# Placing ScalarE's three late z copies behind the conversions of units 5, 6 and 7 in a graph layer with seven-product aggregation

## The chip, the cores and the metric

The kernel runs on one core of one Trainium2 chip. The metric is the device time of one execution in microseconds (us), as the median of several runs; lower is better. Three runs of the kernel before gave 291.36, 293.23 and 296.22 us, so its time is 293.23 us. One further execution was recorded by the hardware profiler, and all stretches and durations below are of that one.

## The reference

The layer aggregates the rows of `x` over a 4096 x 4096 adjacency matrix, mixes them with the node's own features, and normalises the sum:

```
mask = (adj > 0).astype(x.dtype)
deg = jnp.sum(mask, axis=1, keepdims=True)
agg = mask @ x / jnp.maximum(deg, 1.0)
self_f = x @ W_self + b_self
nb_f = agg @ W_nb + b_nb
out = relu(concatenate([self_f, nb_f], axis=-1) @ W_comb + b_comb)
return layernorm(x + out)
```

`x` is 4096 x 256 in f32, `adj` is int32 (64 MB), the weights are 256 x 256 and 512 x 256.

## The kernel before

**The arithmetic.** The weights are folded first: `ws` is W_self times the upper half of W_comb, `wn` is W_nb times the lower half. What a node contributes by itself, `z = x @ ws + bias`, is made once for all 4096 rows, in 16 steps called pairs here (pair m covers two tiles of 128 rows, `z_pair(m)`, L705 to L718: 4 f32 matmuls, which the profile lists as 8). The large product `mask @ x` is made with seven products of half-size blocks instead of eight (Q4, Q2, Q1, Q5, Q7, Q3, Q6, in this order, one PSUM bank each). Its stationary operands, sums and differences of blocks of `x` split into two f16 parts, stay in `st`; its moving operands are combinations of adjacency blocks as 8-bit values in `ring`.

**The staging.** There are four groups g of output columns, and in each eight units u of two adjacency blocks, so 32 units v = 8g + u and 64 blocks n = 2v, 2v + 1. A block passes five stations:

- SP's queue loads it as int32, 1 MB, into one of three buffers `adj_sb` (L238). Load n waits until the conversion of block n - 3 is done (`conv_done`).
- ScalarE converts it to 8-bit values in `ring` (L292, one instruction for each block, `convert_half`). `ring` has four slots of one unit; the first conversion of unit v waits until TensorE has finished unit v - 4 (`unit_done`, or `q_done` for a group's last unit).
- VectorE derives the remaining operands of the unit (`operands(v)`, L472 to L488; the last, L488, gives `d_ready`).
- TensorE multiplies: `unit(g, u)`, 7 products of 4 matmuls, 28 in all (L723), and for a group's last unit (u = 7) product by product, each one ending with `q_done`. Behind the first of them come the 8 small matmuls that count neighbours (`degrees`, L760).
- At the end of a group ScalarE copies the banks Q4, Q1 and Q5 to SBUF (L326, `copies(g)`) and VectorE combines the seven banks in `posts_first` (L507, L509, L510, L513), `posts_second` (L519, L521, L522) and `post_last` (L528). The next group's first unit may write a bank only when its last reader is done (`wait_bank`): Q7 after L519, Q3 after L522, Q6 after L528.

Within group 0 each unit also needs its part of `st`: VectorE makes sums (L439 to L445, `combine`), ScalarE rounds them to f16 (`split_hi(u)`: L301 for the diagonal blocks, L303 for the sums), and VectorE makes the remainder (`split_lo`, L451, L456). `combine(u)` for u above 4 waits for both parts of unit u - 1.

**The pairs around the change.** Thirteen pairs (0 to 12) are made ahead of unit 0, in the six banks that the products do not use yet. The last three, 13, 14 and 15, all use the one bank `aux`, and TensorE has them between units: pair 13 behind unit 3, pair 14 behind unit 4, pair 15 behind unit 5 (L806, L807). ScalarE copies each of them from `aux` to `z` (`copy_z(m)`, L319), so pair 14 waits for the copy of pair 13 and pair 15 for that of pair 14 (`z_copied`, L709, L710). The degree matmuls, also in `aux`, wait for the copy of pair 15. A copy itself waits until its pair is done (`z_done`).

**What sets the order.** Each engine runs its own list, in the order in which the code writes it; nothing is scheduled. ScalarE's list for group 0 is L361 to L377; there `copy_z(13)` stands behind the conversions of unit 7, `copy_z(14)` behind those of unit 8, and `copy_z(15)` behind those of unit 9, then come the three copies of L326. VectorE's list at the end of group 0 is: operands(7), count(0), operands(8), invert_deg(0), posts_first(0), operands(9), posts_second(0), post_last(0) (L668 to L681). On SP's queue only the loads of adjacency blocks are left by then.

Of the kernel before, what the change touches and what calls it, by code (L numbers as in the profile page):

```python
# [33 lines left out]
AHEAD = 13  # L34
# [25 lines left out]
def gnn_layer(nc, adj_t, x_rows, x_t, w_nb, w_self, b_cols, b_comb, out):  # L60
    with ExitStack() as ctx:
# [139 lines left out]
        def z_tile(m):  # L201
            return KP * chunk[m // 2][0] + T * chunk[m // 2][1] + 2 * (m % 2)
# [12 lines left out]
        def z_bank(m):  # L215
            return q[(m + 2) % 6] if m < AHEAD else aux
# [59 lines left out]
        def _(act):  # L276
# [18 lines left out]
            def convert(v):  # L295
                convert_half(v, 0)
                convert_half(v, 1)
# [16 lines left out]
            def copy_z(m):  # L314
                act.wait_ge(z_done, m + 1)
                if m == AHEAD:
                    act.wait_ge(hi_ready, 8)
                    act.wait_ge(lo_ready, 12)
                nc.scalar.activation(z[:, z_tile(m):z_tile(m) + 2, :], z_bank(m)[:].rearrange("p (a n) -> p a n", a=2),  # L319
                                     ACT.Copy).then_inc(z_copied, 1)  # L320
# [49 lines left out]
            for u in range(2, U):  # L370
                split_hi(u)
                convert(u)
            copy_z(13)
            convert(U)
            copy_z(14)
            convert(U + 1)
            copy_z(15)  # L377
            for g in range(G):
                if g > 0:
                    for u in range(2, U):  # L380
# [507 lines left out]
```

## Time and profile before

| | |
|---|---|
| median of three runs | 293.23 us (291.36 to 296.22) |
| the profiled execution | 290.88 us |
| its span, first to last instruction | 289.1 us |
| TensorE busy | 263.7 us, 91% of the span |
| VectorE busy | 214.7 us, 74% |
| ScalarE busy | 180.3 us, 62% |
| DMA | 81.09 MB, mean 280 GB/s |
| granted TensorE clock, mean over the span | 0.973 of full |

The profiled execution takes 290.88 us; 1.8 us of it lie around the span. A timeline row gives the start, the time from the first start to the last end, the engine, the source line, what is written and read with its shape, and the number of instructions; in brackets stands the idle time of the engine before it and what ended that. PE is TensorE, ACT is ScalarE, DVE is VectorE, SPq is the queue of SyncE that issues DMAs. The end of a matmul is modelled, so a row's time includes a tail (0.17 us) that overlaps the next row; the chain of waits lists the same work without it.

### The profile page before, as it was taken

How to read it: one execution, taken by the hardware profiler on the slowest of the kernel's cores; microseconds unless marked ns; L12 is line 12 of the kernel's file. 1: busy time of each engine (PE TensorE's matmuls, PEld its weight loads, DVE VectorE, ACT ScalarE, POOL GpSimd, SP SyncE). 2: the span in 40 equal slices, each digit the busy share in tenths (PEclk: the TensorE clock that was granted, in tenths of full speed). 3: DMA queues.
4: the chain of work that ended last, by engine and by line, in shares of the span. 5: the costliest groups of instructions: out<-in, count | busy, mean ns of one | idle time of the engine just before them, and what ended most of it. 6: DMA issues, size and time to landing. Idle time of an engine off the chain costs nothing.

```text
span 289.1 us, 3393 instructions
## 1 busy us (share of the span) xinstructions
PE 263.7 (91%) x1219; PEld 144.2 (50%) x1219; DVE 214.7 (74%) x481; ACT 180.3 (62%) x155; POOL 0.7 (0%) x6
## 2 busy tenths in 40 slices
PE   7998999996099999999999999999999998999950
PEld 4786844452055445555544455554444554544640
DVE  1079899999970397599988646898785569893694
ACT  2474999977856377655567866655787656516023
POOL 0000000000000000000000000000000000000000
PEclk9999999999579999999999999999999999999996
DMA  7999999986796569999776899998749997001113
GB/s 267 413 415 418 417 376 337 366 298 284 291 352 235 202 190 402 330 333 339 294 258 254 290 357 374 362 367 311 282 202 317 355 350 282 5 2 74 73 37 109
DMA packets 13697, 81.09 MB, mean 280 GB/s; under 512 B 1648, under 2 KB 2032, under 8 KB 5488
## 3 DMA queue, kind: packets, MB, share of 16 engines
q1 hardware_dynamic: 11952, 76.68, 71.2%
q10 hardware_dynamic: 1728, 4.20, 3.7%
q8 instruction: 9, 0.15, 0.2%
q14 instruction: 8, 0.07, 0.1%
HBM read 76.68 MB, written 4.19 MB: 280 GB/s over the span
## 4 chain that ended last, share of the span: by engine, by line
PE 59%; DVE 24%; ACT 6%; DMA 5%; issue 4%; ACTq 0%; DVEq 0%
PE q L723 44%; PE aux L767 5%; DMA adj_sb<-adj_t 5%; DVE st L456 4%; ACT ring L292 3%; DVE ring L483 3%; PE q L767 2%; DVE st L451 2%; PE q L716 2%; PE aux L716 2%; DVE acc L472 2%; DVE acc L481 2%; ACT z L330 1%; DVE z L415 1%; PE aux L701 1%
## 5 line engine op out<-in xcount | busy, mean ns | idle before, releaser
L723 PE MATMUL q<-ring,st 128*128 128x512 fp8e3 x896 | 197.3, 379 | 1.9 <-DVE ring L488 1.8
L292 ACT ACTIVATE ring<-adj_sb,step_bias 128x2048 uint8<-128x2048 int32 x64 | 126.3, 1997 | 51.6 <-DMA adj_sb<-adj_t 35.5
L723 PEld LDWEIGHTS q<-ring,st 128*128 128x128 f16 x896 | 87.1, 98 | 106.2 <-DVE ring L488 2.7
L472 DVE TENSOR_TENSOR acc<-acc,ring 128x1024 uint16<-128x1024 uint16 x28 | 19.2, 687 | 24.2 <-ACT ring L292 24.2
L483 DVE TENSOR_TENSOR ring<-ring 128x768 int32<-128x768 int32 x32 | 30.4, 951 | 0.1
L488 DVE TENSOR_TENSOR ring<-ring,neg 128x512 int32<-128x512 int32 x32 | 22.1, 692 | 3.4
L716 PE MATMUL q<-ws,scratch 128*128 128x256 f32 x104 | 23.1, 381 | 0.7 <-ACT ws L354 0.7
L767 PE MATMUL aux<-wn,scratch 128*128 128x256 f32 x96 | 23.0, 382 | 0.3 <-DVE z L537 0.3
L716 PEld LDWEIGHTS q<-ws,scratch 128*128 128x128 f32 x104 | 19.6, 190 | 3.7 <-ACT ws L354 1.1
L767 PEld LDWEIGHTS aux<-wn,scratch 128*128 128x128 f32 x96 | 18.0, 190 | 4.8 <-DVE z L537 1.7
L326 ACT ACTIVATE scratch<-q 128x512 f32<-128x512 f32 x12 | 7.1, 593 | 19.8 <-PE q L723 19.8
L481 DVE TENSOR_TENSOR acc<-acc,ring 128x1024 uint16<-128x1024 uint16 x28 | 19.2, 684 | 0.0
L716 PE MATMUL aux<-ws,scratch 128*128 128x256 f32 x24 | 7.5, 469 | 9.4 <-ACT z L319 9.4
L330 ACT ACTIVATE z<-z,shift,r 128x256 f32<-128x256 f32 x24 | 12.4, 589 | 1.6 <-ACT z L330 1.6
L552 DVE BATCH_NORM_STATS2 stats<-z 128x6 f32<-128x256 f32 x32 | 12.0, 418 | 0.5
L545 DVE SCALAR_TENSOR_TENSOR z<-z,x_flat 128x512 f32<-128x512 f32 x16 | 11.0, 686 | 0.1
L716 PEld LDWEIGHTS aux<-ws,scratch 128*128 128x128 f32 x24 | 5.6, 237 | 11.0 <-issue 9.9
L340 ACT ACTIVATE std<-mv,eps 128x2 f32<-128x2 f32 x4 | 1.2, 296 | 14.8 <-DVE mv L555 14.8
L537 DVE SCALAR_TENSOR_TENSOR z<-aux,rdeg,z 128x256 f32<-128x256 f32 x24 | 10.4, 476 | 0.0
L310 ACT ACTIVATE adj_sb<-x_flat 128x1024 f32<-128x1024 f32 x8 | 8.4, 1051 | 1.8 <-DMA x_flat<-x_rows 1.6
L303 ACT ACTIVATE st<-comb,scale 128x1280 f16<-128x1280 f32 x5 | 6.8, 1357 | 4.2 <-DVE comb L445 4.2
L499 DVE TENSOR_SCALAR deg<-aux,scale 128x8 f32<-128x8 f32 x4 | 0.9, 220 | 11.3 <-PE aux L760 11.3
(91 smaller groups left out, 168.6 us busy)
## 6 DMA issues: line engine op xcount, KB each, us to landing
adj_sb<-adj_t SPq DMA_DIRECT2D x64, 1024.0 KB, 6.9
scratch<-x_t SPq DMA_DIRECT2D x8, 512.0 KB, 7.4
x_flat<-x_rows SPq DMA_DIRECT2D x8, 512.0 KB, 8.5
out<-z ACTq DMA_DIRECT2D x6, 512.0 KB, 2.6
out<-z ACTq DMA_DIRECT2D x3, 256.0 KB, 2.0
ring<-w_self SPq DMA_DIRECT2D x1, 512.0 KB, 3.7
ring<-w_nb SPq DMA_DIRECT2D x1, 512.0 KB, 5.7
bc<-b_comb ACTq DMA_DIRECT2D x1, 128.0 KB, 5.1
```

Of the source, the lines that this page charges most:

```text
L292: nc.scalar.activation(ring[:, v % SLOTS, k, 0:4, :], adj_sb[:, n % ADJ, :, :], ACT.Sigmoid, bias=step_bias[:], scale=STEP).then_inc(conv_ ...
L330: nc.scalar.activation(z[:, tile, :], z[:, tile, :], ACT.Identity, bias=shift[:, i:i + 1], scale=r[:, 3, i:i + 1]).then_inc(o_ready, 1)
L456: nc.vector.scalar_tensor_tensor(out=st[:, u, 1, 0:5, :, :], in0=sums(u), scalar=scale[:], in1=st[:, u, 0, 0:5, :, :], op0=ALU.mult, op1=A ...
L472: nc.vector.tensor_tensor(lanes, lanes, slot[:, :, 2:4, :].bitcast(U16), ALU.add).then_inc(summed, 1)
L481: nc.vector.tensor_tensor(lanes, lanes, slot[:, :, 0:2, :].bitcast(U16), ALU.add).then_inc(summed, 1)
L483: nc.vector.tensor_tensor(slot[:, :, 4:7, :].bitcast(I32), slot[:, :, 0:3, :].bitcast(I32), slot[:, :, NEG22, :].bitcast(I32).unsqueeze(2) ...
L488: nc.vector.tensor_tensor(slot[:, :, 1:3, :].bitcast(I32), slot[:, :, 1:3, :].bitcast(I32), neg11[:].bitcast(I32).unsqueeze(2).to_broadcas ...
L545: nc.vector.scalar_tensor_tensor(out=z[:, at:at + 2, :], in0=z[:, at:at + 2, :], scalar=0.0, in1=x_sb[:, j // 2, tile:tile + 2, :], op0=AL ...
L552: nc.vector.bn_stats(stats[:, 2 * j + i, :], z[:, tile0(g, j) + i, :]).then_inc(stats_ready, 1)
L716: last = nc.tensor.matmul(z_bank(m)[:, i * D:(i + 1) * D], xt[:, c % XT, at:at + P], ws[:, k, :], start=(k == 0), stop=(k == KD - 1))
L723: last = nc.tensor.matmul(q[j][:], st[:, u, part, LEFT[j], k, :], ring[:, (U * g + u) % SLOTS, k, RIGHT[j], :].bitcast(F8), start=(u == 0 ...
L767: last = nc.tensor.matmul(bank[:, i * D:(i + 1) * D], c_t[:, c, j // 2, at:at + P], wn[:, c, :], start=(c == 0 and i == 0), stop=(c == KD ...
```

## The change

ScalarE's copies of pairs 13, 14 and 15 are placed behind the conversions of units 5, 6 and 7, each ahead of the next unit's `split_hi`, instead of behind those of units 7, 8 and 9. Nothing else differs: the same instructions with the same waits, on all engines.

```diff
             for u in range(2, U):
                 split_hi(u)
                 convert(u)
-            copy_z(13)
+                if u >= 5:
+                    copy_z(AHEAD + u - 5)
             convert(U)
-            copy_z(14)
             convert(U + 1)
-            copy_z(15)
```

ScalarE's list before, from the conversions of unit 5 (the first two rows) to those of unit 6 and the split of unit 7:

```order
L292 ACTIVATE ring<-adj_sb,step_bias 128x2048 [waits unit_done,adj_landed1]
L292 ACTIVATE ring<-adj_sb,step_bias 128x2048 [waits adj_landed2]
L301 ACTIVATE st<-x_flat,scale 128x512 [waits scale_ready]
L303 ACTIVATE st<-comb,scale 128x1280 [waits comb_ready]
L292 ACTIVATE ring<-adj_sb,step_bias 128x2048 [waits unit_done,adj_landed0]
L292 ACTIVATE ring<-adj_sb,step_bias 128x2048 [waits adj_landed1]
L301 ACTIVATE st<-x_flat,scale 128x512 [waits scale_ready]
```

The same place of the changed kernel:

```order
L292 ACTIVATE ring<-adj_sb,step_bias 128x2048 [waits unit_done,adj_landed1]
L292 ACTIVATE ring<-adj_sb,step_bias 128x2048 [waits adj_landed2]
L319 ACTIVATE z<-aux 128x512 [waits lo_ready,hi_ready,z_done]
L301 ACTIVATE st<-x_flat,scale 128x512 [waits scale_ready]
L303 ACTIVATE st<-comb,scale 128x1280 [waits comb_ready]
L292 ACTIVATE ring<-adj_sb,step_bias 128x2048 [waits unit_done,adj_landed0]
L292 ACTIVATE ring<-adj_sb,step_bias 128x2048 [waits adj_landed1]
L319 ACTIVATE z<-aux 128x512 [waits z_done]
L301 ACTIVATE st<-x_flat,scale 128x512 [waits scale_ready]
```

A copy of L319 now stands between the conversions of a unit and the next unit's split; the first is that of pair 13, the second that of pair 14.

ScalarE's list before, from the conversions of unit 7 (the first two rows) to the end of group 0, where L326 are the copies of three product banks:

```order
L292 ACTIVATE ring<-adj_sb,step_bias 128x2048 [waits unit_done,adj_landed2]
L292 ACTIVATE ring<-adj_sb,step_bias 128x2048 [waits adj_landed0]
L319 ACTIVATE z<-aux 128x512 [waits lo_ready,hi_ready,z_done]
L292 ACTIVATE ring<-adj_sb,step_bias 128x2048 [waits unit_done,adj_landed1]
L292 ACTIVATE ring<-adj_sb,step_bias 128x2048 [waits adj_landed2]
L319 ACTIVATE z<-aux 128x512 [waits z_done]
L292 ACTIVATE ring<-adj_sb,step_bias 128x2048 [waits unit_done,adj_landed0]
L292 ACTIVATE ring<-adj_sb,step_bias 128x2048 [waits adj_landed1]
L319 ACTIVATE z<-aux 128x512 [waits z_done]
L326 ACTIVATE scratch<-q 128x512 [waits q_done] x3
```

The same place of the changed kernel:

```order
L292 ACTIVATE ring<-adj_sb,step_bias 128x2048 [waits unit_done,adj_landed2]
L292 ACTIVATE ring<-adj_sb,step_bias 128x2048 [waits adj_landed0]
L319 ACTIVATE z<-aux 128x512 [waits z_done]
L292 ACTIVATE ring<-adj_sb,step_bias 128x2048 [waits unit_done,adj_landed1]
L292 ACTIVATE ring<-adj_sb,step_bias 128x2048 [waits adj_landed2]
L292 ACTIVATE ring<-adj_sb,step_bias 128x2048 [waits unit_done,adj_landed0]
L292 ACTIVATE ring<-adj_sb,step_bias 128x2048 [waits adj_landed1]
L326 ACTIVATE scratch<-q 128x512 [waits q_done] x3
```

Behind the conversions of unit 7 stands now the copy of pair 15; the four conversions of units 8 and 9 follow without a copy between them, and the three bank copies stand right behind them.

## Rows read from the trace of the kernel before

**Rows 1.** The page's first part: busy time and share of TensorE.

```profile
PE 263.7 (91%) x1219; PEld 144.2 (50%) x1219; DVE 214.7 (74%) x481; ACT 180.3 (62%) x155; POOL 0.7 (0%) x6
```

**Rows 2.** Chain of waits, 66 to 112 us: start, us, what.

```profile
74.41 3.88 ACT ring L292 x2
...
82.65 6.04 PE q L723 x28
88.69 1.73 PE aux L716 x8
```

**Rows 3.** Timeline of TensorE, 60 to 250 us.

```profile
61.59 1.89 PE L716 MATMUL aux<-ws,scratch 128*128 128x256 f32 x8
63.31 6.21 PE L723 MATMUL q<-ring,st 128*128 128x512 fp8e3 x28
78.92 3.73 PE L716 MATMUL aux<-ws,scratch 128*128 128x256 f32 x8 [9.40 <-ACT z L319]
...
97.37 17.71 PE L723 MATMUL q<-ring,st 128*128 128x512 fp8e3 x80
...
245.53 2.76 PE L723 MATMUL q<-ring,st 128*128 128x512 fp8e3 x12 [1.28 <-DVE ring L488]
```

**Rows 4.** Timeline of ScalarE, 59 to 139 us.

```profile
59.84 3.88 ACT L292 ACTIVATE ring<-adj_sb,step_bias 128x2048 uint8<-128x2048 int32 x2
...
65.86 1.36 ACT L303 ACTIVATE st<-comb,scale 128x1280 f16<-128x1280 f32 x1 [1.53 <-DVE comb L445]
67.12 3.88 ACT L292 ACTIVATE ring<-adj_sb,step_bias 128x2048 uint8<-128x2048 int32 x2
...
81.32 2.00 ACT L292 ACTIVATE ring<-adj_sb,step_bias 128x2048 uint8<-128x2048 int32 x1 [0.65 <-DMA adj_sb<-adj_t]
88.79 3.90 ACT L292 ACTIVATE ring<-adj_sb,step_bias 128x2048 uint8<-128x2048 int32 x2 [4.99 <-PE q L723]
97.36 0.60 ACT L326 ACTIVATE scratch<-q 128x512 f32<-128x512 f32 x1 [4.20 <-PE q L723]
...
138.48 3.90 ACT L292 ACTIVATE ring<-adj_sb,step_bias 128x2048 uint8<-128x2048 int32 x2 [3.26 <-PE q L723]
```

**Rows 5.** Windows 69.52 to 82.51 and 280 to 282 us: TensorE busy, clock (PEclk), DMA share.

```profile
69.52:72.27 2.75, 0.00 (x0) 0.00 (x0) 2.62 (x4) 2.10 (x2) 0.00 (x0) 1.00 0.56 214
72.27:78.92 6.65, 0.00 (x1) 0.04 (x1) 6.54 (x12) 5.78 (x5) 0.00 (x0) 0.50 0.76 278
78.92:82.51 3.59, 3.59 (x9) 2.69 (x10) 3.22 (x7) 2.94 (x2) 0.00 (x0) 0.50 1.02 408
...
280.00:282.00 2.00, 0.00 (x0) 0.00 (x0) 1.97 (x8) 0.74 (x3) 0.00 (x0) 1.00 0.30 114
```

**Rows 6.** Timeline of VectorE, 68 to 108 us: L488 of units 5 and 7, the bank combinations.

```profile
68.40 0.69 DVE L488 TENSOR_TENSOR ring<-ring,neg 128x512 int32<-128x512 int32 x1
...
81.22 0.69 DVE L488 TENSOR_TENSOR ring<-ring,neg 128x512 int32<-128x512 int32 x1
...
99.92 0.69 DVE L509 TENSOR_TENSOR scratch<-q,scratch 128x512 f32<-128x512 f32 x1 [0.81 <-ACT scratch L326]
...
105.19 0.68 DVE L519 TENSOR_TENSOR scratch<-scratch,q 128x512 f32<-128x512 f32 x1
...
107.18 0.69 DVE L528 TENSOR_TENSOR scratch<-scratch,q 128x512 f32<-128x512 f32 x1
```

**Rows 7.** Source line L238: the one load issued from 80 to 82 us; then all 64.

```profile
L238 SPq DMA_DIRECT2D adj_sb<-adj_t x1: 327/327/327, 80.7 to 80.7; - x1
DMA to landing us min/median/max: 7.0/7.0/7.0
...
DMA to landing us min/median/max: 4.7/6.9/10.3
```

**Rows 8.** Timeline of ScalarE, 220 to 250 us: first and last of nine conversions.

```profile
221.63 2.00 ACT L292 ACTIVATE ring<-adj_sb,step_bias 128x2048 uint8<-128x2048 int32 x1 [1.33 <-DMA adj_sb<-adj_t]
...
246.78 2.00 ACT L292 ACTIVATE ring<-adj_sb,step_bias 128x2048 uint8<-128x2048 int32 x1 [0.43 <-DMA adj_sb<-adj_t]
```

## The prediction

> **What bounds the kernel now.** I read the page first: TensorE is busy for 91% of the span [rows 1], so only its idle time and its slow stretches can be won. Next the chain of waits around the change: it leads from the two conversions of unit 7 (74.41, 3.88 us) over the z copy to pair 14 and on to unit 5's products [rows 2]. The timeline of TensorE has the price: unit 4 ends at 63.31 + 6.21 = 69.52, and pair 14 starts at 78.92 after 9.40 us idle, put down to ScalarE's L319, the copy of pair 13 [rows 3]. Pair 13 itself had ended at 61.59 + 1.89 = 63.48 [rows 3]: its copy stood behind other work for 14 us. The windows show a second cost: the granted clock is 1.00 for the first 2.75 us of the pause, 0.50 (the 1.2 GHz level) from 72.27 to 82.51, so pair 14 runs at half speed [rows 5]: 3.73 us [rows 3] against 1.73 for pair 15 [rows 2]. Nothing else on TensorE in the middle of the run is of this size; the longest other pause behind it is 1.28 us [rows 3].
>
> **The copies, part by part.** No instruction is added or removed. Three copies of about 0.6 us (the bank copy of the same shape takes 0.60 [rows 4]) move forward on ScalarE.
>
> Copy 13 comes behind unit 5's conversions, which end at 59.84 + 3.88 = 63.72 [rows 4], when pair 13 is done: it runs to 64.3. Next come L301 and L303; L303 was idle for 1.53 us until VectorE's sums, at 65.86 [rows 4], which covers the 0.6 us. VectorE's sums for the unit wait only for the split before it, so nothing on VectorE moves. Cost 0; without this cover it would be 0.6 us on the conversions.
>
> TensorE then starts pair 14 behind unit 4. It ends at 69.52 + 1.73 = 71.25 instead of 82.65 [rows 2, 3]: **11.40 us earlier** (9.40 of pause, 2.00 of clock). Its other condition, the last of eight x_t chunks, is a load issued ahead of the block loads; no row has this engine waiting for it, so I take it as landed.
>
> Copy 14 comes behind unit 6's conversions, which end at 67.12 + 3.88 = 71.00 [rows 4]. It waits 0.3 us for pair 14 and ends near 71.9. The 1.53 us idle ahead of L303 is there a second time, in unit 7, so cost 0 again. Unit 5's operands are ready at 68.40 + 0.69 = 69.09 [rows 6], so unit 5 takes 71.25 to 77.29 (6.04 for 28 matmuls [rows 2]) and pair 15 follows to 79.02, its copy condition long met.
>
> Copy 15 comes behind unit 7's conversions, which end at 78.29 [rows 2]. It waits for pair 15, from 78.29 to 79.1, and ends at 79.65. Behind it in ScalarE's list stand the conversions of units 8 and 9 and the bank copies; behind the conversions stand SP's loads. The first conversion of unit 8 ended at 81.32 - 0.65 = 80.67 before [rows 4]; it ends now near 81.55, 0.9 us later. The second waited for its load until 81.32 [rows 4], so it slips only to 83.5 against 83.32. Unit 8's operands follow 0.2 us later than before and are not needed before 91 us.
>
> TensorE: unit 6 from 79.02 to 85.06, then unit 7, whose operands are ready at 81.22 + 0.69 = 81.91 [rows 6]. All is 11.40 us earlier, so the second product of unit 7, at 97.37 before [rows 3], starts at 85.97, and with 24 matmuls of 6.04 / 28 = 0.216 us the group ends near 91.3.
>
> **What gives part of it back.** In the old run this point was far behind ScalarE: unit 9's conversions waited 4.99 us for TensorE (88.79) and the bank copy 4.20 us (97.36) [rows 4]. Now TensorE is ahead. The bank copies stand behind both conversions of unit 9, and the second of these needs load 19. It was issued at 80.7, behind the first conversion of unit 8, and landed 7.0 us later, at 87.7 [rows 7]; its issue slips by 0.9. Call its landing L: 87.7 if the transfer in front of it hides the slip, 88.6 if not. I take the middle, 88.15, for nothing in the rows prefers either.
>
> From L the chain is: conversion, 1.99 less 0.09 of overlap (two take 3.90, one 2.00 [rows 4]), to L + 1.9; first bank copy 0.60 and its hand-over 0.03, then L507, 0.61 to L509's start: L + 3.14. From L509's start (99.92) to the end of L519 are 5.95 us (105.87) and to the end of L528 7.95 us (107.87) [rows 6]; operands(9) lies between and is part of it. So bank Q7 is free at L + 9.1 = 97.25, where TensorE could use it at 91.3 + 4 x 0.863 = 94.75: a new pause of 2.5 us, followed by short ones for Q3 and Q6. Before, unit 0 of group 1 ended at 97.37 + 17.71 - 6.04 = 109.04 [rows 2, 3], 1.17 behind the end of L528. Now: L + 3.14 + 7.95 + 1.17 = L + 12.26 = 100.4. **The gain there is 109.04 - 100.4 = 8.6 us; 2.8 of the 11.4 are given back.**
>
> A sentence from the Trainium skill belongs here ("TensorE: Matmul & The Clock Gate", the section on the architecture of the array): ScalarE's and VectorE's queues are strictly first in, first out. The trace agrees, since copy 13 did not pass the conversions ahead of it for 14 us [rows 2, 3]. With a queue that let ready copies pass, the bank copies would go at 86 us, and the sum would be the full 11.4; with a strict one it is 8.6.
>
> Later groups: in the stretch where loads are the limit, nine conversions take (246.78 - 221.63) / 8 = 3.14 us each [rows 8], 50.2 us for a group's sixteen, against 55.2 us of TensorE (8 units of 6.04, and four L767 pairs at the 1.73 of a z pair). So the feed, now pressed harder, keeps up: with loads 20 and 21 landing 3.14 us apart behind L, unit 10's conversions end at 94.4 + 2.0 = 96.4, and the unit is due at 100.4 + 6.04 + 1.73 = 108.2; operands take some 3 us between. By unit 12 of the old run ScalarE waits for TensorE again (3.26 us at 138.48 [rows 4]), and from such a point the run repeats itself, shifted. I cost the rest at 0.
>
> **Sum.** 290.88 (the profiled execution: span 289.1 and 1.8 around it) - 8.6 = 282.3. The median of the runs is 2.35 above that execution and I do not know why, so I add half of it: **283.5**. Bounds by the nearest rows: a load that lands after 4.7 us gives L = 86.3 and a gain of 10.5; one after 10.3 us gives L = 91.9 and a gain of 4.9 [rows 7]. In times: 280.4 to 286.0 on the profiled base. Carried to the median's base, the far end is 293.23 - 4.9 = 288.3.
>
> **Rivals.**
>
> - *The bank copies are in time.* For it: before, they only waited for TensorE. Against: the order of ScalarE's list and L's arithmetic. It gives the whole 11.4: 279.5, or 280.7 with the half step.
> - *The clock falls in the new pause.* The old pause of 9.40 us lost the clock 2.75 us after the matmuls ended, while near the end of the run 280 to 282 us, without a matmul in it, still has 1.00 [rows 5], and 1.28 us of pause at 245.53 come without a fall [rows 3]. The new pause of 2.5 us lies just under 2.75. If the clock falls, the rest of the low stretch with matmuls costs half of itself: at least as before, 3.59 / 2 = 1.8 us, at most (6.65 + 3.59) / 2 = 5.1 us [rows 5]. Gain 6.8 to 3.5, time 284.1 to 287.4, or up to 289.7 on the median's base.
> - *Load 19 comes late*, up to the 10.3 us above: 286.0.
> - *Nothing moves:* TensorE would wait for something else at pair 14, the x_t chunk. Time 290.9. Against: the wait ended at 78.92, when the copy behind the conversions (78.29 and 0.6) had just ended [rows 2, 3].
> - *Slower: the loads become the limit.* The old pause let the stream of blocks get ahead; without it TensorE catches up with it in groups 1 to 3 and every group is paced by the loads. Three groups would have to lose more than 8.6 us, 2.9 each: 58.1 us for sixteen loads, 3.63 us each. From there on the kernel is slower; at 3.9 us a load it would be 290.88 - 8.6 + 3 x 7.2 = 303.9. Against: the measured 3.14 [rows 8].
>
> The Trainium skill has a rule for the second rival (same page, "A second HAM failure mode: psum-queue depth-cycling"): matmul groups with many short pauses between PSUM banks can make the clock swing between its two levels. The old trace does not show it for pauses of up to 1.28 us; the new stretch, with three pauses on banks, is nearer to it, and by the rule the gain would be that rival's.
>
> **How the numbers follow.** Chances: forecast 0.50, copies in time 0.16, clock 0.22, late load 0.05, nothing 0.04, slower 0.03. A measurement of this kernel tells about 2%, 5.9 us, from no change. The forecast, the first rival and the better part of the clock rival and of the late load lie beyond it: faster 0.85, same 0.12, slower 0.03. The range goes from 279.5, the whole 11.4 without the half step, to 288.3, which takes in the late load and most of the clock rival; past its ends I leave 0.15.
>
> **What would show it.** Right: no pause in front of pair 14 and clock 1.00 from 69 to 83 us; pair 14 ending near 71.25; L319 at 63.7, 71.3 and 79.1; the first bank copy near 90, behind the second conversion of unit 9; unit 0 of group 1 ending near 100.4 after a pause of some 2.5 us that ends with L519; afterwards the old spacing. Wrong: a bank copy near 87 us, a clock of 0.50 near 97, a pause in front of pair 14 that a DMA ends, or waits for L488 in groups 1 and 2.

## The result and the profile after

The changed kernel takes 283.34 us (median of four runs, 282.85 to 283.95) against 293.38 us of the kernel before (four runs, 291.36 to 296.22): a ratio of 0.9681, 95% interval 0.9625 to 0.9737. It is faster. Two later comparisons of the same two kernels gave 0.9716 (0.9627 to 0.9806) and 0.9740 (0.9698 to 0.9781), so the gain is 2.6 to 3.2%, the first comparison at the upper end; there the kernel before has a median of 293.38 us, in the later comparisons 291.27 to 291.42. The ratios leave out executions more than 1.5% above the fastest of their kernel, among them the profiled one of `e8_before_half_loads`, which took 321.13 us with a granted clock of 0.85 nearly throughout. The profiled execution takes 282.85 us, 8.03 less than the one of before; its span is 281.1 us. Lines behind the changed list (L378 on) have a number one lower than before.

TensorE's timeline around the change, 62 to 110 us, answers to [rows 3]:

```profile
62.66 6.21 PE L722 MATMUL q<-ring,st 128*128 128x512 fp8e3 x28
68.70 1.89 PE L715 MATMUL aux<-ws,scratch 128*128 128x256 f32 x8
70.43 6.21 PE L722 MATMUL q<-ring,st 128*128 128x512 fp8e3 x28
76.47 1.89 PE L715 MATMUL aux<-ws,scratch 128*128 128x256 f32 x8
78.20 7.07 PE L722 MATMUL q<-ring,st 128*128 128x512 fp8e3 x32
...
85.31 6.33 PE L722 MATMUL q<-ring,st 128*128 128x512 fp8e3 x28
91.92 2.76 PE L722 MATMUL q<-ring,st 128*128 128x512 fp8e3 x12 [0.28 <-DVE scratch L508]
97.19 1.04 PE L722 MATMUL q<-ring,st 128*128 128x512 fp8e3 x4 [2.50 <-DVE scratch L518]
98.38 9.49 PE L722 MATMUL q<-ring,st 128*128 128x512 fp8e3 x36 [0.16 <-DVE scratch L521]
107.71 1.89 PE L766 MATMUL aux<-wn,scratch 128*128 128x256 f32 x8
```

Pair 14 (68.70) follows unit 4 without a pause and takes 1.89 us with its tail, where it took 3.73 behind 9.40 us of idle time. The price is in the last rows: a new pause of 2.50 us ahead of bank Q7, released by L518 (the old L519), and then 36 matmuls in 9.49 us, where 36 at full speed take 7.94. The windows say why (columns: length, busy time of TensorE, its weight loads, VectorE, ScalarE and GpSimd, granted clock, DMA share, GB/s):

```profile
94.00:98.00 4.00, 1.50 (x8) 0.41 (x5) 3.89 (x8) 3.41 (x2) 0.00 (x0) 1.00 0.91 338
98.00:102.00 4.00, 3.84 (x12) 1.38 (x11) 3.79 (x8) 2.07 (x2) 0.00 (x0) 0.57 0.99 363
102.00:110.00 8.00, 8.00 (x39) 4.36 (x37) 7.03 (x14) 5.94 (x3) 0.00 (x0) 1.00 0.96 345
```

The clock fell to 0.50 for 3.4 us, from 98.15 us on, when the matmuls had already started again (97.19). ScalarE's timeline of the same stretch answers to [rows 4]:

```profile
63.94 0.57 ACT L319 ACTIVATE z<-aux 128x512 f32<-128x512 f32 x1
64.42 0.71 ACT L301 ACTIVATE st<-x_flat,scale 128x512 f16<-128x512 f32 x1
65.83 1.36 ACT L303 ACTIVATE st<-comb,scale 128x1280 f16<-128x1280 f32 x1 [0.70 <-DVE comb L444]
...
70.89 0.57 ACT L319 ACTIVATE z<-aux 128x512 f32<-128x512 f32 x1
...
73.12 1.36 ACT L303 ACTIVATE st<-comb,scale 128x1280 f16<-128x1280 f32 x1 [1.04 <-DVE comb L444]
...
78.40 0.60 ACT L319 ACTIVATE z<-aux 128x512 f32<-128x512 f32 x1
78.89 1.99 ACT L292 ACTIVATE ring<-adj_sb,step_bias 128x2048 uint8<-128x2048 int32 x1
82.95 2.00 ACT L292 ACTIVATE ring<-adj_sb,step_bias 128x2048 uint8<-128x2048 int32 x1 [2.07 <-DMA adj_sb<-adj_t]
85.52 2.00 ACT L292 ACTIVATE ring<-adj_sb,step_bias 128x2048 uint8<-128x2048 int32 x1 [0.56 <-DMA adj_sb<-adj_t]
87.99 2.00 ACT L292 ACTIVATE ring<-adj_sb,step_bias 128x2048 uint8<-128x2048 int32 x1 [0.47 <-DMA adj_sb<-adj_t]
89.90 1.55 ACT L326 ACTIVATE scratch<-q 128x512 f32<-128x512 f32 x3
```

(The x3 of the last row are the three bank copies.) The idle time ahead of L303 shrank from 1.53 us to 0.70 and 1.04: the copies went into it, and L303 itself did not move (65.83 and 73.12, against 65.86 and 73.14). The three bank copies, which waited 4.20 us for TensorE before, now stand behind the last conversion of unit 9. The chain of waits shows the whole new path in one view; it answers to [rows 2]:

```profile
68.86 1.73 PE aux L715 x8
70.59 6.04 PE q L722 x28
76.63 1.74 PE aux L715 x8
...
78.40 0.02 ACT z L319
...
78.89 2.00 ACT ring L292
...
80.91 7.05 DMA adj_sb<-adj_t
...
87.99 0.13 ACT ring L292
...
89.90 0.59 ACT scratch L326
...
96.45 0.68 DVE scratch L518
...
98.38 9.49 PE q L722 x36
```

TensorE releases the copy of pair 15, behind that copy stands the first conversion of unit 8, behind that the issue of load 19 (80.91, landing at 87.96), and so on to bank Q7. Before, the path went through the copy of pair 13.

The first links are looser than this view draws them. Loads 17, 18 and 19 land 2.5 us apart (82.93, 85.50 and 87.96 us) while the DMA engines are busy for 0.95 of the time from 80 to 88 us, so load 19 stands behind the loads ahead of it as well as behind its own issue. The run e0 below tells the two apart.

The 8.03 us between the two profiled executions, piece by piece:

| stretch | before | after | difference |
|---|---|---|---|
| start of unit 4 | 63.31 | 62.66 | -0.65 |
| from there to the end of pair 14 | 19.34 | 7.93 | -11.41 |
| from there to the first L767 pair of group 1 | 32.26 | 37.12 | +4.86 |
| from there to the last matmul | 163.80 | 162.98 | -0.82 |
| the rest | 12.17 | 12.16 | -0.01 |

### The profile page after: what moved, and what is told of

Same layout as the page of the kernel before. It is cut to its first block, busy times and chain, and to the rows that moved or that the text cites. A ratio compares the mean times of both kernels' runs of the same rounds, so it can differ in the third digit from the quotient of the medians.

```text
span 281.1 us, 3393 instructions
## 1 busy us (share of the span) xinstructions
PE 262.6 (93%) x1219; PEld 142.9 (51%) x1219; DVE 214.9 (76%) x481; ACT 180.4 (64%) x155; POOL 0.7 (0%) x6
## 4 chain that ended last, share of the span: by engine, by line
PE 66%; DVE 15%; DMA 7%; ACT 6%; issue 4%; ACTq 0%; DVEq 0%
PE q L722 51%; DMA adj_sb<-adj_t 7%; PE aux L766 6%; ACT ring L292 3%; PE q L766 2%; PE q L715 2%; PE aux L715 2%; DVE ring L482 2%; ACT z L330 1%; DVE z L414 1%; PE q L776 1%; DVE st L455 1%; DVE ring L487 1%; DVE acc L471 1%; PE aux L700 1%
## 5 line engine op out<-in xcount | busy, mean ns | idle before, releaser
L722 PE MATMUL q<-ring,st 128*128 128x512 fp8e3 x896 | 199.4, 381 | 3.6 <-DVE scratch L518 2.5
L487 DVE TENSOR_TENSOR ring<-ring,neg 128x512 int32<-128x512 int32 x32 | 22.1, 692 | 3.4
L326 ACT ACTIVATE scratch<-q 128x512 f32<-128x512 f32 x12 | 6.9, 591 | 13.4 <-PE q L722 13.4
L474 DVE TENSOR_SCALAR neg<-ring 128x512 uint16<-128x512 uint16 x32 | 9.1, 285 | 0.0
L477 DVE TENSOR_SCALAR ring<-ring 128x512 uint16<-128x512 uint16 x32 | 9.1, 285 | 0.0
L303 ACT ACTIVATE st<-comb,scale 128x1280 f16<-128x1280 f32 x5 | 6.8, 1353 | 1.7 <-DVE comb L444 1.7
L455 DVE SCALAR_TENSOR_TENSOR st<-comb,scale,st 128x1280 f16<-128x1280 f32 x5 | 7.7, 1544 | 0.0
```

What stands on the lines that cost most here:

```text
L455: nc.vector.scalar_tensor_tensor(out=st[:, u, 1, 0:5, :, :], in0=sums(u), scalar=scale[:], in1=st[:, u, 0, 0:5, :, :], op0=ALU.mult, op1=A ...
L487: nc.vector.tensor_tensor(slot[:, :, 1:3, :].bitcast(I32), slot[:, :, 1:3, :].bitcast(I32), neg11[:].bitcast(I32).unsqueeze(2).to_broadcas ...
L722: last = nc.tensor.matmul(q[j][:], st[:, u, part, LEFT[j], k, :], ring[:, (U * g + u) % SLOTS, k, RIGHT[j], :].bitcast(F8), start=(u == 0 ...
```

## The experiments

Twelve runs follow, on four chips: e0 to e3 on the first, e4 to e7 on the second, e8 to e10 on the third, e11 on the fourth. Runs on one chip share the runs of the kernel before, and ratios are the figures to compare across chips. Edits are given against the changed kernel, that of e8 against the kernel before. The runs stand in the order of the questions they answer.

### The same kernel again: what is steady in it

`e0_changed_again` and `e10_changed_5_rounds` are the changed kernel, without an edit.

> The changed kernel once more, as the yardstick for the others of this call. My theory: 0.968 of the kernel before, about 283.3 us; copies of pairs 13, 14, 15 near 64, 71 and 78.5 us; a pause of 2 to 3 us on TensorE near 95 us that ends with L518, and the clock at 0.50 for a few us behind it or not, as it falls. Rival (the clock fell only once by chance): no row at 0.50 near 98 us in most profiles.

> The changed kernel once more on the chip of this call, as the yardstick for the one before. My theory: 0.965 to 0.975 of the kernel before; the clock falls behind the pause near 95 us if the pause is 2.5 us or longer and stays if it is near 1.5 us. Rival (the fall goes by chance alone): a fall behind a pause of 1.5 us, or none behind one of 2.5 us.

Measured: 283.76 us (280.56 to 286.63), ratio 0.9716 (0.9627 to 0.9806), and 283.95 us (282.85 to 284.66), ratio 0.9740 (0.9698 to 0.9781). TensorE behind the pause, first in e0, then in e10:

```profile
96.34 1.04 PE L722 MATMUL q<-ring,st 128*128 128x512 fp8e3 x4 [1.49 <-DVE scratch L518]
97.54 7.94 PE L722 MATMUL q<-ring,st 128*128 128x512 fp8e3 x36 [0.16 <-DVE scratch L521]
```

```profile
96.55 10.44 PE L722 MATMUL q<-ring,st 128*128 128x512 fp8e3 x40 [2.50 <-DVE scratch L518]
```

In e0 the pause is 1.49 us, the clock stays and the execution takes 280.56 us; in e10 it is 2.50 us again, the clock falls for 3.4 us and it takes 282.85. The step from the last conversion of unit 9 to TensorE's next matmul is the same in all three profiles: 87.99 to 97.19, 87.14 to 96.34, 87.35 to 96.55, each time 9.20 us. What differs is how far that conversion lies behind TensorE's own work: from the start of unit 4 (62.66, 63.41, 62.15) to it are 25.33, 23.73 and 25.20 us. In e0 unit 4 starts latest and the loads land earliest. Part of the spread is the clock, but not all of it: another execution of e0 took 284.30 us at the same mean clock, 0.991, as the one of 280.56. It has no profile, so where it lost 3.7 us is not known.

ScalarE's conversions of blocks 16 to 19 in e0 show what sets the landing of load 19:

```profile
79.15 0.60 ACT L319 ACTIVATE z<-aux 128x512 f32<-128x512 f32 x1 [0.73 <-PE aux L715]
79.65 1.99 ACT L292 ACTIVATE ring<-adj_sb,step_bias 128x2048 uint8<-128x2048 int32 x1
...
87.14 2.00 ACT L292 ACTIVATE ring<-adj_sb,step_bias 128x2048 uint8<-128x2048 int32 x1 [0.48 <-DMA adj_sb<-adj_t]
```

Copy 15 and the conversion behind it are 0.76 us later than in the first profile, so load 19 is issued at 81.7 instead of 80.9. It lands earlier all the same, at 87.1 instead of 87.96: 5.5 us from issue to landing, not 7.05. The loads are again 2.5 us apart, with the DMA engines busy for 1.00 of the time from 80 to 88 us. In these profiles the landing follows from the stream of loads, and the place of copy 15 does not show in it. Why load 17 itself, issued at 76.4 to 76.6 us, landed at 81.3 before, at 82.9 in the first profile of the changed kernel and at 82.2 in e0, is not known.

### One copy alone, two copies alone

`e1_only_copy13`:

```diff
-                if u >= 5:
-                    copy_z(AHEAD + u - 5)
+                if u == 5:
+                    copy_z(13)
             convert(U)
+            copy_z(14)
             convert(U + 1)
+            copy_z(15)
```

> Only the copy of pair 13 is moved; 14 stays behind unit 8's conversions, 15 behind unit 9's. My theory (each copy is a wait of its own, and the next one takes the place of the one removed): pair 14 starts with no pause at 69 us, but pair 15 waits from 77 us for a copy that stands behind unit 8's conversions, to about 84 us, a pause of 6 to 7 us with a fall of the clock; of the 11.4 us some 3 to 5 remain, so about 287 to 290 us. Rival (the first copy is the whole cost): the same time as with all three moved, 283 us.

`e2_copies13_14`:

```diff
-                if u >= 5:
+                if 5 <= u < 7:
                     copy_z(AHEAD + u - 5)
             convert(U)
             convert(U + 1)
+            copy_z(15)
```

> The copies of pairs 13 and 14 are moved, 15 stays behind unit 9's conversions. My theory: pairs 14 and 15 start without a pause, but the neighbour counts (L759, bank aux), due at 85 us, wait for the copy of pair 15 behind the last conversion of unit 9, to about 90.5 us: a pause of 5 us, after which unit 7's last 24 matmuls still have to run (to 96) while VectorE's chain from the bank copies (90.5 on) ends near 99 as in the changed kernel. So the pause ahead of Q7 vanishes and the two overlap: 1 to 3 us slower than with all three moved, 284 to 286 us. Rival (copy 15 does not matter, nothing needs it early): 283 us and no pause at 85 us.

Measured: e1 288.19 us, ratio 0.9922 (0.9882 to 0.9963); e2 285.72 us, ratio 0.9839 (0.9770 to 0.9909); the changed kernel on the same chip 283.76 us, 0.9716. TensorE's waits, first e1 at pair 15, then e2 at the neighbour counts:

```profile
83.39 3.50 PE L717 MATMUL aux<-ws,scratch 128*128 128x256 f32 x8 [7.20 <-ACT z L319]
```

```profile
90.25 0.35 PE L760 MATMUL aux<-one,counts 128*128 128x1 bf16 x8 [5.35 <-ACT z L319]
90.47 19.19 PE L723 MATMUL q<-ring,st 128*128 128x512 fp8e3 x80
```

Each copy is a wait of its own. With only the first one moved the pause moves from pair 14 to pair 15 and shrinks from 9.40 to 7.20 us; with two it moves to the counts and is 5.35 us. The rivals (the first copy is all, the third does not matter) fall, the first by time and row, the second by its row: in time alone the intervals of e2 and the changed kernel overlap. By the ratios the three steps are worth about 0.8, 0.8 and 1.2%.

### Are the moved copies free on ScalarE

`e6_copies_doubled` makes each of the three copies twice:

```diff
+        twice = sb("twice", [P, 2, D], F32)
...
+                if m >= AHEAD:
+                    nc.scalar.activation(twice[:], z_bank(m)[:].rearrange("p (a n) -> p a n", a=2), ACT.Copy)
                 nc.scalar.activation(z[:, z_tile(m):z_tile(m) + 2, :], z_bank(m)[:].rearrange("p (a n) -> p a n", a=2),
```

> The changed kernel with the copies of pairs 13, 14, 15 each made twice, the extra one into a spare tile and ahead of the real one. My theory (they lie under ScalarE's waits for VectorE's sums and for load 17): the idle time ahead of L303 shrinks by 0.5 to 0.6 us in units 6 and 7, TensorE's pairs start as before, time within 0.6 us of the changed kernel. Rival (the cover is used up, each extra copy delays the feed): 1.7 us slower, and L303 of unit 6 and 7 starting 0.5 us later.

Measured: 282.32 us (281.72 to 284.35), ratio 0.9705 (0.9649 to 0.9761). ScalarE around pair 13:

```profile
63.07 0.57 ACT L321 ACTIVATE twice<-aux 128x512 f32<-128x512 f32 x1
63.55 0.58 ACT L322 ACTIVATE z<-aux 128x512 f32<-128x512 f32 x1
64.03 0.71 ACT L302 ACTIVATE st<-x_flat,scale 128x512 f16<-128x512 f32 x1
65.31 1.36 ACT L304 ACTIVATE st<-comb,scale 128x1280 f16<-128x1280 f32 x1 [0.57 <-DVE comb L447]
```

Even with twice the copying ScalarE idles 0.57 us for VectorE's sums there, and again in the next unit, and the ratio is that of the changed kernel. The cover that the prediction named is real and not used up. Behind pair 15, which has no such cover, the first conversion of unit 8 starts 0.52 us later than in e10 (78.90, 78.38), and the last of unit 9 at the same time (87.39, 87.35): the loads hide that too.

### Is it the loads that take time back

`e7_half_loads` is the changed kernel, `e8_before_half_loads` the kernel before, both with loads from block 16 on that leave out the second half of each block:

```diff
-                sp.dma_start(adj_sb[:, n % ADJ, :, :], adj_t[n // KP, n % KP]).then_inc(adj_landed[n % ADJ], 16)
+                part = slice(0, 2) if n >= KP else slice(0, 4)
+                sp.dma_start(adj_sb[:, n % ADJ, part, :], adj_t[n // KP, n % KP, :, part, :]).then_inc(adj_landed[n % ADJ], 16)
```

> The changed kernel with the loads from block 16 on cut to their first half (512 KB of 1 MB); it leaves out the second half of each such block, so the converted values there are old ones. My theory (what was given back depends on the landing of load 19, and in group 3 the loads pace a little): load 19 lands 2 to 4 us earlier, the pause ahead of Q7 falls under 0.5 us, the pauses near 225 to 237 us go, the clock is 1.00 from 5 us to the end: 276 to 278.5 us. Rival (the order of the engines' lists alone makes the pause, loads or not): the pause near 95 us stays at 1.5 us or more and the time is above 280 us.

> The kernel before with the same halved loads from block 16 on as e7; it leaves out the second half of each such block. My theory (the pause in front of pair 14 is an order of instructions, not of data, and without late loads nothing is given back): the pause of 9.4 us and the low clock behind it stay, and this kernel is 11 to 12 us slower than e7, so 288.3 to 289.3 us with a spread below 1 us. Rival (part of the pause in front of pair 14 depends on loads): the pause is 2 us or more shorter. Rival (the runs of the kernel before differ among themselves because the clock falls here or there in the pause): the spread stays at 3 us or more.

Measured: e7 277.29 us (277.07 to 277.46), ratio 0.9519 (0.9475 to 0.9564). e8 288.83, 287.41 and 288.85 us, ratio 0.9898 (0.9840 to 0.9956); no row of its profile is used. TensorE in e7:

```profile
94.79 1.04 PE L723 MATMUL q<-ring,st 128*128 128x512 fp8e3 x4 [0.15 <-DVE scratch L519]
95.99 7.94 PE L723 MATMUL q<-ring,st 128*128 128x512 fp8e3 x36 [0.16 <-DVE scratch L522]
```

With faster loads the pause ahead of Q7 is 0.15 us, the clock stays, the timeline lists no other pause from there to the end, and the four runs lie within 0.4 us of each other. Between e8 and e7 lie 288.83 - 277.29 = 11.5 us of median, or 3.8% by the ratios, which is 11.0 us with about 2 us of uncertainty, the two being on different chips. This is what moving the copies is worth when nothing is given back. That e8's pause in front of pair 14 is still 9.4 us is inferred from this time; no row shows it. The spread of the changed kernel comes with the loads: the kernels with full loads on e7's chip spread by 1.8 to 3.0 us. Of e8 the three runs are 1.4 us apart, more than the expected 1 us and too few to say the same of the kernel before.

### Which list gives the time back, and can it be kept

Three kernels reorder the end of group 0. ScalarE's part (A):

```diff
             convert(U)
-            convert(U + 1)
+            convert_half(U + 1, 0)
+            copies(0)
+            convert_half(U + 1, 1)
...
-                copies(g)
                 if g > 0:
+                    copies(g)
```

VectorE's part (B):

```diff
                 posts_first(g)
-                if g < G - 1:
+                if 0 < g < G - 1:
                     operands(U * (g + 1) + 1)
                 posts_second(g)
                 if g < G - 1:
                     post_last(g)
+                if g == 0:
+                    operands(U + 1)
```

`e3_bank_copies_first` has both, `e4_scalar_order` and `e11_scalar_order_5_rounds` only A, `e5_vector_order` only B.

> All three copies moved, and besides at the end of group 0 the bank copies stand between the two conversions of unit 9 on ScalarE, and VectorE combines all seven banks ahead of the operands of unit 9. My theory (the 2.8 us given back, and the clock behind them, come from the bank copies and combinations queued behind unit 9): unit 0 of group 1 follows group 0 without a pause above 0.5 us, clock 1.00 from 5 us to the end, 3 to 5 us less than the changed kernel: 278.5 to 280.5 us. Rival A (the loads set the pace from here on, so a saved pause comes back as waits for L487 in group 1): 282 to 283.5 us. Rival B (unit 9's operands, now later, make unit 1 wait): a new pause of 1 to 3 us at unit 1, 281 to 283 us.

> Of the last kernel only ScalarE's part: the bank copies stand between the two conversions of unit 9, VectorE's order is as in the changed kernel. My theory: L506 starts 2 to 3 us earlier, but L518 still stands behind operands(9), which needs the conversion of block 19 (done near 90.3 now); so the pause ahead of bank Q7 shrinks to about 0.5 to 1 us and the clock stays. 1 to 3 us below the changed kernel of the same base: 280 to 282.5 us. Rival (ScalarE's copies are all that holds the banks): no pause at all.

> Only VectorE's part: all seven banks are combined ahead of operands(9), the bank copies stay behind both conversions of unit 9. My theory: L518 ends 3.3 us earlier (without operands(9) in between), so TensorE has no pause ahead of Q7; but operands(9) ends only near 98.8 and unit 1 of group 1, due at 97, waits 1.5 to 2 us for L487. So 1 to 2 us below the changed kernel, 281 to 283 us, clock without a fall. Rival (only the copies' place counts): the pause of 1.5 to 2.5 us ahead of Q7 is unchanged.

> The kernel of e4 (ScalarE's bank copies between the two conversions of unit 9, nothing else) once more, to see whether it beats the changed kernel. My theory (the pause ahead of bank Q7 is under 1 us, so the clock never falls there, and what the loads take back is smaller than that): ratio to the kernel before 0.960 to 0.968, against 0.968, 0.972 and 0.974 of the changed kernel. Rival (the loads take it all back, as in e9): 0.970 or more, with a pause above 2.4 us somewhere behind 100 us.

| kernel | us (range) | ratio (interval) |
|---|---|---|
| e3, A and B | 282.97 (278.68 to 283.57) | 0.9647 (0.9527 to 0.9768) |
| e4, A | 280.61 (279.61 to 282.65) | 0.9643 (0.9584 to 0.9701) |
| e11, A, more rounds | 281.35 (279.89 to 285.90) | 0.9632 (0.9588 to 0.9676) |
| e5, B | 282.12 (280.81 to 282.61) | 0.9678 (0.9628 to 0.9729) |

TensorE in e3:

```profile
84.83 17.67 PE L726 MATMUL q<-ring,st 128*128 128x512 fp8e3 x80
...
120.64 3.48 PE L770 MATMUL aux<-wn,scratch 128*128 128x256 f32 x8 [2.60 <-DVE z L538]
```

In e4:

```profile
95.19 1.04 PE L724 MATMUL q<-ring,st 128*128 128x512 fp8e3 x4 [0.53 <-DVE scratch L520]
...
114.51 1.99 PE L768 MATMUL aux<-wn,scratch 128*128 128x256 f32 x8 [2.40 <-DVE z L538]
```

In e5:

```profile
98.40 6.22 PE L724 MATMUL q<-ring,st 128*128 128x512 fp8e3 x28 [1.11 <-DVE ring L487]
```

So both lists hold the banks. With B alone the pause ahead of Q7 is gone and comes back smaller in front of unit 1, as expected; with A alone it is 0.53 us. With both, group 1 starts without a pause (80 matmuls in 17.67 us, 17.71 in the kernel before), and in this execution the saving is lost 25 us later, in a pause of 2.60 us ahead of a pair, with the clock falling 0.4 us before it ends. It is released by L538, which stands in VectorE's list behind operands that waited for a conversion, and that for a load: ScalarE's longest idle time there is

```profile
109.21 2.00 ACT L292 ACTIVATE ring<-adj_sb,step_bias 128x2048 uint8<-128x2048 int32 x1 [3.47 <-DMA adj_sb<-adj_t]
```

Of e3's expectation the first part came true (no pause at the bank) and the rest did not. Its rival A has the size and the load at the root, but it named waits for the operands (L487), and the wait is for L538: when the conversion of that late load is done (113.69 us), VectorE works for 6.0 us on what stands ahead of L538 in its list. e9 below takes this up. Another execution of e3 took 278.68 us and did not lose the saving; it has no profile. On time alone e3, whose ratio rests on two executions, is inconclusive against the changed kernel. A alone is probably better than the changed kernel: its two ratios, 0.9643 and 0.9632, lie below all three of the changed kernel, 0.9681, 0.9716 and 0.9740. With five rounds each the intervals do not meet (0.9588 to 0.9676, 0.9698 to 0.9781), but they are from different chips, and against the first comparison they do. The difference is 0.4 to 1.1%; A is not told apart from e3 or e5.

`e9_scalar_order_pre` tried to win the next pause too, on top of A: in groups 1 to 3 each L538 comes one unit's operands earlier.

```diff
-                    for u in range(2, 5):
+                    for u in range(2, 4):
                         operands(U * g + u)
                     for j in range(3):
                         pre(g - 1, j, aux)
-                        operands(U * g + 5 + j)
+                        operands(U * g + 4 + j)
...
+                    operands(U * g + 7)
                     pre(g - 1, 3, aux)
```

> The kernel of e4 with, in groups 1 to 3, each L538 (which frees bank aux for the next pair) ahead of the operands of a unit instead of behind them. My theory (with the bank copies early, what holds TensorE near 112 us is L538 queued behind operands that wait for a load): the pause of 2.4 us in front of the second pair of group 1 goes, no new one above 1 us before 230 us: 277.5 to 279.5 us. Rival (the loads pace groups 1 to 3 whatever VectorE's order): a pause of the same size turns up at a wait for L489, 280 to 281.5 us.

Measured: 284.62 us, ratio 0.9762 (0.9716 to 0.9807): worse than A alone, and not told apart from the changed kernel on the same chip (0.9740). TensorE, then VectorE, in group 3:

```profile
230.49 1.89 PE L769 MATMUL aux<-wn,scratch 128*128 128x256 f32 x8
236.61 5.30 PE L725 MATMUL q<-ring,st 128*128 128x512 fp8e3 x12 [4.24 <-DVE ring L489]
```

```profile
232.41 0.88 DVE L538 SCALAR_TENSOR_TENSOR z<-aux,rdeg,z 128x256 f32<-128x256 f32 x2 [2.02 <-PE aux L769]
233.21 0.68 DVE L473 TENSOR_TENSOR acc<-acc,ring 128x1024 uint16<-128x1024 uint16 x1
...
235.87 0.69 DVE L489 TENSOR_TENSOR ring<-ring,neg 128x512 int32<-128x512 int32 x1
```

The pauses in groups 1 and 2 are gone as meant, though every load is still made in full, so the order of VectorE's list had a part in them. In group 3 VectorE stands 2.02 us in L538, waiting for TensorE's pair, with the operands of unit 6 queued behind it; their conversion had ended at 229.8. TensorE needs them right behind that pair, waits 4.24 us, and the clock falls on top (12 matmuls in 5.30 us, 2.76 elsewhere). Neither expectation had this cause: it is VectorE's order again, not the loads. The same edit in groups 1 and 2 only was not tried.

## Why the prediction was right

**The size of what is removed** was predicted as 11.40 us (9.40 of pause, 2.00 of clock). In the profile it is 11.41; between e8 and e7 it is 11.5, within the uncertainty given there.

**The cover on ScalarE** (copies 13 and 14 cost nothing) held: L303 did not move, and e6 doubled the copies for nothing.

**The path of what is given back** held from the landing of load 19 on: the last conversion of unit 9, the bank copies, L518. The chain to L518's end was put at L + 9.1; it is 87.96 to 97.13, 9.17. The new pause was put at 2.5 us and is 2.50 in two profiles and 1.49 in the third. The links ahead of the landing came out in number (87.96; 88.15 taken) and only in part in cause. The prediction took 7.0 us from an issue that copy 15 delays, and left open whether the load in front hides the delay; e0 and e6 show that it does. Load 17 landed at 82.93, not 81.32, which the prediction did not foresee; unit 8's operands were still in time. That the two lists and the load make it, and not one of them, is shown by e3, e4, e5 and e7. The Trainium skill's statement that ScalarE's and VectorE's queues are strictly first in, first out ("TensorE: Matmul & The Clock Gate", the section on the architecture of the array) was the sum's turning point, and these runs agree: moving the same instructions within the two lists removes the pause.

**What was missed is a term of the sum that stood among the rivals.** The fall of the clock in the new pause had a chance of 0.22 and was left out of the forecast. It happened in two of three profiles of the changed kernel, so the clock of 0.50 that the prediction had named as a sign of being wrong was there. Against the profile without a fall it cost 1.55 us in the first and 1.30 us in e10, below the rival's lower bound of 1.8. The reason given for leaving it out, that 2.5 us lies just under 2.75, did not hold: in e10 the clock fell 2.4 us behind the last matmul, and in the first profile 3.5 us behind it, 0.96 us after the matmuls had started again. Shorter pauses on the banks did not lower it: in e0, e4, e7 and e11 it stayed at 1.00. From pair 14 on 4.86 us were given back, not 2.8: 1.55 of clock, 2.50 for Q7, 0.28 and 0.16 at other banks, and 0.37 of tails. In e0 it was 1.9 us.

**And one was missed on the other side:** 0.82 us came back behind group 1, which I had cost at 0, because the pauses of group 3 are not a fixed shift: they are 0.35 to 1.5 us each and change from execution to execution with the loads.

On the profiled base the forecast was 282.3 and the execution took 282.85. That the median (283.34) lies within 0.2 of the 283.5 owes something to chance: the half step for the unexplained 2.35 us was a guess, and the start of the program, 0.65 us earlier here, and 0.82 us in the last group went my way. Of the other rivals, the copies being in time, a late load 19, no effect, and pacing by the loads in the way that I described it did not happen; a milder form of the last did in e3, together with VectorE's order.

## What to carry to other kernels

When a wait is removed, follow the next instruction on each engine's list, not only the waiting one: here a stream of loads and two lists decided how much of 11.4 us stayed. A chain of waits names the issue of a late load, but here the later issue of e0 landed earlier, so compare a second execution before trusting such a link. A pause on TensorE is best priced with the clock behind it, and the pause that remains matters more than its length suggests. Before a producer is moved earlier in a list, look for what it would wait for there: in e9 a wait on TensorE in front of operands cost more than the pause it removed.

## What the runs showed of the hardware

- Pauses on TensorE and the clock: at pauses of 2.50 (three profiles), 2.60, 4.24, 5.35, 7.20 and 9.40 us the granted clock fell to 0.50; at pauses of 2.40 us and less it did not in any profile. The low stretches lasted 3.4 us (pauses of 2.50, 2.60 and 5.35), 6.8 us (4.24 and 7.20) and 10.2 us (9.40). One pause of 2.40 us and three of 2.50 are too few to call the space between them a limit.
- At the three pauses of 2.50 us nearly all of the low stretch lay under matmuls: the fall came 0.96 us behind the restart (after), or about 0.1 us ahead of it (e6, e10). Of 3.4 us at half clock 1.55 and 1.30 us were lost (after, e10).
- Three loads of 1 MB in the queue landed 2.5 us apart with the DMA engines busy for 0.95 to 1.00 of the time (after and e0, 80 to 88 us); load 19 took 7.05 us from issue to landing when issued at 80.9 and 5.5 us when issued at 81.7.
- The same program starts its units at times that differ by 1.3 us between executions (unit 4 at 62.15 to 63.41), before any of the work that the change touches.
